# Row norms by a Gram matrix, rows by halves, and the first expert pair's mixing weights by matrix products

### Which function is being tuned?

```python
# hyperbolic feed-forward: plin(x, w, b) = expmap0(logmap0(x) @ w + b); logmap0 clamps the row norm
ff = plin(plin(xm, w_f1, b_f1), w_f2, b_f2)
x  = mobius_add(residual, expmap0(g_mlp * logmap0(ff)))
# experts: cw is zero but for the 8 chosen ones of a token
def body(acc, ws):
    wg, wu, wdn, cw = ws
    hmid = jax.nn.silu(x @ wg) * (x @ wu)
    return (acc + cw[:, None] * (hmid @ wdn), None)
```

### Which lines change?

- **Gram form.** The fold now makes `G = w_f1 @ w_f1.T`, `w_f1 @ w_f2` and `w_f1 @ b_f1` in one set of products. The norm of the inner row becomes `r*r*(u.T G u) + 2*r*(u.(w_f1 b_f1)) + |b_f1|^2`: two products with G, a multiplication by `u` of each half on VectorE, sums over features by products with ones, and one column more in the fold's products. The inner rows, their scaling and their squares go.
- **Rows by halves.** The output projection's rows, the gating and the sums of squares are issued for four tiles at a time; the first half's clamp moves into the attention loop. The products for the inner sums that GpSimd made go to VectorE, and of the scaling by the last factor VectorE keeps 2 of 8 tiles.
- **Mixing.** The first two pairs' wide weights come from products of a broadcast column of the table with the identity, 64 columns each, and no wide copies are made. The first pair goes ahead of the table; the second pair comes after the first unit of the loop, whose first step is peeled.
- **After the loop.** Each half of the tokens goes on as soon as its own last expert product is there.

```diff
...
@@ -73,8 +73,7 @@
     RING = 4
     WS = 4
     LAG = 3
-    F1_BANKS = (7, 2, 3, 0, 1, 6)
-    XY_POOL = 3
...
-        w_f2 = sb("w_f2", [P, KF, D])
+        FW = sb("FW", [P, KF, 2 * D + 1])
+        GF = sb("GF", [P, 3 * D + 2])
...
-        fold = BIG1[:, 1, 2 * FF:2 * FF + 2 * D].rearrange("p (i n) -> p i n", i=2)
+        gram, fold1, bsq = GF[:, 0:D], GF[:, 2 * D + 1:3 * D + 1], GF[:, 3 * D + 1:3 * D + 2]
+        fold0_g = GF[:, D:2 * D + 1]
+        F2_BANKS = (4, 5, 0)
+        def f2_of(t, c0=0, c1=D):
+            return PS[:, F2_BANKS[t // 3], t % 3 * (D + 4) + c0:t % 3 * (D + 4) + c1]
         ringw = BIG1[:, 0, 0:RING * 3 * P].rearrange("p (s k n) -> p s k n", s=RING, k=3)
...
@@ -331,12 +332,11 @@
             sp.wait_ge(sem("values_mm"), B * NH // 4)
             load(w2, a["L1_cond_W2"], "ld_w2")
-            sp.wait_ge(sem("sqf_ready"), NT)
...
@@ -405,11 +405,6 @@
             pool.wait_ge(sem("ar_ready"), NT)
             G.memset(low, 0.0).then_inc(sem("low_zero"), 1)
-            for k, src in enumerate((xt, x1)):
-                pool.wait_ge(sem("wv_ready"), k + 1)
-                G.tensor_tensor(tmp[:, 0:XY_POOL, :], src[:, 0:XY_POOL, :], wv[:, 0:XY_POOL, :], ALU.mult)\
-                    .then_inc(sem("xy_made"), 1)
...
@@ -600,27 +595,27 @@
             transposed(u, "oh_ready", 0, "ohT_mm")
             wo(0)
-            pe.wait_ge(sem("ld_f1"), 32)
-            for i, src in enumerate((w_f1, b_f1)):
-                for k in range(KF):
-                    m = T.transpose(PS[:, 4 + i, k * P:(k + 1) * P], src[:, k * P:(k + 1) * P], ident[:, :])
+            pe.wait_ge(sem("ld_f1"), 16)
+            for k in range(KF):
+                m = T.transpose(PS[:, 4, k * P:(k + 1) * P], w_f1[:, k * P:(k + 1) * P], ident[:, :])
             m.then_inc(sem("foldT_mm"), 1)
...
-            pe.wait_ge(sem("ld_f2"), 32)
-            for i in range(2):
-                for k in range(KF):
-                    m = T.matmul(PS[:, 0, i * D:(i + 1) * D], foldT[:, i, k, :], w_f2[:, k, :],
-                                 start=(k == 0), stop=(k == KF - 1))
+            pe.wait_ge(sem("ld_f2"), 48)
+            for k in range(KF):
+                T.matmul(PS[:, 0, 0:2 * D + 1], FW[:, k, 0:D], FW[:, k, :], start=(k == 0), stop=(k == KF - 1))
+            for k in range(KF):
+                m = T.matmul(PS[:, 0, 2 * D + 1:3 * D + 2], FW[:, k, 2 * D:2 * D + 1].to_broadcast([P, P]),
+                             FW[:, k, D:2 * D + 1], start=(k == 0), stop=(k == KF - 1))
             m.then_inc(sem("fold_mm"), 1)
@@ -636,33 +631,29 @@
             for n in range(2):
                 transposed(u, "u2_ready", n, "u2T_mm", 4)
+            pe.wait_ge(sem("fold_ready"), 1)
             pe.wait_ge(sem("low_ready"), 1)
             pe.wait_ge(sem("wqT_ready"), 1)
+            for n in range(2):
+                pe.wait_ge(sem(("uT_ready", "uT_second")[n]), 4)
+                T.matmul(PS[:, 2 + n, :], gram, uT[:, n * HALF:(n + 1) * HALF], start=True, stop=True)\
+                    .then_inc(sem("y_mm"), 1)
+            row_norms(1)
+            for t in range(NT):
+                if t % 4 == 0:
+                    pe.wait_ge(sem("z_ready"), t // 4 + 1)
+                m = T.matmul(PS[:, 7, t:t + 1], SQ[:, TOK + t * P:TOK + (t + 1) * P], ones[:, 0:1],
+                             start=True, stop=True)
+            m.then_inc(sem("sums_mm"), 1)
+            for t in range(NT):
+                m = T.matmul(f2_of(t, 0, D + 1), uT[:, t * P:(t + 1) * P], fold0_g, start=True, stop=True)
+                if t in (2, 5, 7):
+                    m.then_inc(sem("f2_mm"), 1)
             for k in range(4):
                 m = T.transpose(PS[:, 6, k * P:(k + 1) * P], low[:, k, :, :].rearrange("p b r -> p (b r)"),
                                 ident[:, :])
             m.then_inc(sem("lowT_mm"), 1)
-            pe.wait_ge(sem("fold_ready"), 1)
-            for t in range(NT):
-                if t % 4 == 0:
-                    pe.wait_ge(sem(("uT_ready", "uT_second")[t // 4]), 4)
-                m = T.matmul(PS[:, 4 + t // 4, (t % 4) * P:(t % 4 + 1) * P], uT[:, t * P:(t + 1) * P], fold[:, 0, :],
-                             start=True, stop=True)
-                if t % 4 == 3:
-                    m.then_inc(sem("f2_mm"), 1)
-            for t in range(NT):
-                if t == 0:
-                    row_norms(1)
-                if F1_BANKS[t % len(F1_BANKS)] == 1:
-                    pe.wait_ge(sem("nu_read"), 2)
-                if F1_BANKS[t % len(F1_BANKS)] == 6:
-                    pe.wait_ge(sem("lowT_ready"), 1)
-                if t >= len(F1_BANKS):
-                    pe.wait_ge(sem("f1_raw"), t - len(F1_BANKS) + 1)
-                T.matmul(PS[:, F1_BANKS[t % len(F1_BANKS)], :], uT[:, t * P:(t + 1) * P], w_f1[:, :],
-                         start=True, stop=True).then_inc(sem("f1_mm"), 1)
...
@@ -733,20 +724,33 @@
-            def mixing(turn, src, parts):
+            def mixing(turn, experts):
                 for n in range(2):
-                    if turn < 2:
-                        pe.wait_ge(sem("cw_ready"), 1 + turn * (n + 1))
+                    pe.wait_ge(sem("cw_ready"), 1)
                     if turn > 0:
-                        pe.wait_ge(sem("cwT_ready"), 2 * turn + n)
+                        pe.wait_ge(sem("cwT_ready"), 2 * turn - 1 + n)
                     for t in range(HT):
-                        m = T.transpose(PS[0:parts, 6 + n, t * P:(t + 1) * P], src[:, HT * n + t, :], ident[:, :])
+                        c = slice(t * P, (t + 1) * P)
+                        if experts is None:
+                            m = T.transpose(PS[0:NE, 6 + n, c], tmp[:, HT * n + t, 0:NE], ident[:, :])
+                        else:
+                            for i, e in enumerate(experts):
+                                m = T.matmul(PS[64 * i:64 * i + 64, 6 + n, c],
+                                             tmp[:, HT * n + t, e:e + 1].to_broadcast([P, 64]), ident[:, :],
+                                             start=True, stop=True)
                     m.then_inc(sem("cwT_mm"), 1)
-            mixing(0, tmp[:, :, 0:NE], NE)
-            for i in range(SPREAD):
-                mixing(1 + i, repeated[i].rearrange("p t e k -> p t (e k)"), P)
-            with pe.Fori(0, UNITS // STEP - 1) as it:
+            mixing(0, (0, 1))
+            mixing(1, None)
+            for k in range(STEP):
+                if (k + LAG) % 2 == 0:
+                    pe.wait_ge(sem("w_split"), (k + LAG) // 2 + 1)
+                gate_up(k + LAG + 2, (k + LAG) % 2, (k + LAG) // 2 % WS)
+                down(k + 2, k % 4, k % 2, k // 2 % WS)
+                if k == 0:
+                    mixing(2, (2, 3))
+            with pe.Fori(1, UNITS // STEP - 1) as it:
                 for k in range(STEP):
                     if (k + LAG) % 2 == 0:
...
-            pe.wait_ge(sem("x1T_ready"), 2)
             pe.wait_ge(sem("eff_ready"), 2)
             for b in range(B):
+                if b % 2 == 0:
+                    pe.wait_ge(sem("x1T_ready"), b // 2 + 1)
...
-            def projected(k):
-                A.activation(table_scratch[:, :], magic_neg[:, :], ACT.Tanh)
-                tile_squares(ar, 0, 18, "sqar_ready", ready=("ar_ready", NT * k + 1))
-                act.wait_ge(sem("wv_ready"), k + 1)
-                for t in range(NT):
+            def row_sums(k, n):
+                for t in range(HT * n, HT * n + HT):
+                    act.wait_ge(sem("ar_ready"), NT * k + t + 1)
+                    A.activation(SQ[:, t * D:(t + 1) * D], ar[:, t, :], ACT.Square, accum_out=st[:, 18, t:t + 1])\
+                        .then_inc(sem("sqar_ready"), 1)
+            def gated_sums(k, n):
+                act.wait_ge(sem("wv_ready"), 2 * k + n + 1)
+                for t in range(HT * n, HT * n + HT):
                     A.activation(SQ[:, TOK + t * D:TOK + (t + 1) * D], wv[:, t, :], ACT.Square,
                                  accum_out=st[:, 19, t:t + 1]).then_inc(sem("sqwv_ready"), 1)
-                act.wait_ge(sem("xy_made"), k + 1)
-                for t in range(XY_POOL):
-                    A.activation(SQ[:, 2 * TOK + t * D:2 * TOK + (t + 1) * D], tmp[:, t, :], ACT.Copy,
-                                 accum_out=st[:, 17, t:t + 1]).then_inc(sem("sqwv_ready"), 1)
+            def angles(k):
...
+            def scaled(k):
                 act.wait_ge(sem("gyro_ready"), 2 * k + 1)
-                for t in range(HT, NT):
+                for t in range(SCALED, NT):
...
-            for i in range(2):
-                copy_out(foldT[:, i].rearrange("p k n -> p (k n)"), 4 + i, "foldT_mm", 1, "foldT_ready")
+            act.wait_ge(sem("foldT_mm"), 1)
+            A.activation(FW[:, :, 0:D], PS[:, 4, :].rearrange("p (k n) -> p k n", k=KF), ACT.Copy)\
+                .then_inc(sem("foldT_ready"), 1)
+            A.activation(table_scratch[:, :], magic_neg[:, :], ACT.Tanh)
```

(198 more changed lines are left out.)

4 lines of the change are left out of this document (removed).

### Where does the old version spend its time?

How to read it: one execution, slowest core, us unless ns; L and a number is a source line. 1 busy time by engine, 2 the same in 40 slices (tenths; PEclk the granted TensorE clock), 3 DMA queues, 4 the chain that set the end, 5 groups by cost and what they waited for, 6 DMA issues and landing times.

```text
span 369.7 us, 5521 instructions
## 1 busy us (share of the span) xinstructions
PE 299.7 (81%) x1516; PEld 221.7 (60%) x1516; DVE 288.3 (78%) x753; ACT 204.8 (55%) x389; POOL 65.4 (18%) x67
## 2 busy tenths in 40 slices
PE   4888889998599871495999999999999997692036
PEld 4555556654599830453788888888888884430025
DVE  4989935566789498679699999999989895558991
ACT  3222667885472258653666666666666653249820
POOL 6000549100010001201022222232222230000100
PEclk9966559999765596578899999999999998888558
DMA  5700000002300003000699877876777700000001
GB/s 142 205 8 2 0 0 2 3 2 63 167 0 3 0 0 86 1 0 2 158 224 200 190 174 185 178 175 164 165 182 179 155 2 0 0 0 0 0 1 59
DMA packets 34083, 28.42 MB, mean 77 GB/s; under 512 B 20419, under 2 KB 29647, under 8 KB 33936
## 3 DMA queue, kind: packets, MB, share of 16 engines
q1 hardware_dynamic: 34064, 28.19, 32.1%
HBM read 27.39 MB, written 0.79 MB: 76 GB/s over the span
## 4 chain that ended last, share of the span: by engine, by line
PE 57%; DVE 33%; ACT 5%; issue 3%; DMA 1%; DVEq 0%; ACTq 0%
PE PS L699 34%; PE PS L538 4%; PE PS L510 3%; DVE pmax L1638 2%; PE PS L525 2%; PE PS L813 2%; PE PS L798 2%; PE PS L470 1%; DVE BIG L1484 1%; PE PS L743 1%; ACT SQ L918 1%; ACT pexp L905 1%; DVE BIG L1326 1%; DMA xt<-in_x_dram 1%; DVE nh L1296 1%
## 5 line engine op out<-in xcount | busy, mean ns | idle before, releaser
L699 PE MATMUL PS<-hTs,wsplit 128*128 128x512 f32 x384 | 99.1, 393 | 0.0
L699 PEld LDWEIGHTS PS<-hTs,wsplit 128*128 128x128 f32 x384 | 71.9, 188 | 18.3 <-issue 0.8
L977 ACT ACTIVATE SQ<-PS 128x512 f32<-128x512 f32 (+1 forms) x66 | 39.4, 597 | 36.3 <-PE PS L699 34.3
L699 PE MATMUL PS<-qkT,wsplit 128*128 128x512 f32 x192 | 55.4, 398 | 1.0 <-DVE qkT L1590 1.0
L418 POOL TENSOR_TENSOR wsplit<-BIG,wsplit 128x384 fp32r<-128x384 f32 x32 | 32.9, 1028 | 121.8 <-ACT wsplit L1007 112.9
L1508 DVE TENSOR_TENSOR PS<-SQ,PS 128x512 f32<-128x512 f32 x62 | 42.9, 693 | 7.4 <-PE PS L699 7.1
L984 ACT ACTIVATE qkT<-PS 128x512 fp32r<-128x512 f32 x62 | 37.1, 598 | 15.1 <-DVE PS L1596 14.8
L1590 DVE TENSOR_TENSOR qkT<-PS,qkT 128x512 fp32r<-128x512 f32 x62 | 42.6, 687 | 2.4 <-ACT qkT L984 0.7
L1596 DVE TENSOR_TENSOR PS<-PS,BIG 128x512 f32<-128x512 f32 x62 | 42.8, 690 | 0.0
L699 PEld LDWEIGHTS PS<-qkT,wsplit 128*128 128x128 f32 x192 | 35.8, 188 | 10.4 <-DVE qkT L1590 2.3
L905 ACT ACTIVATE pexp<-PS 128x1024 f32<-128x1024 f32 x32 | 31.0, 1022 | 10.2 <-PE PS L525 10.1
(11 more groups left out here) (334 smaller groups left out, 501.6 us busy)
## 6 DMA issues: line engine op xcount, KB each, us to landing
BIG<-cw_dram SPq DMA_DIRECT2D x60, 256.0 KB, 4.0
BIG<-in_L_cond_W_dram SPq DMA_DIRECT2D x1, 2048.0 KB, 9.0
BIG<-in_L_ffn_We_gate_dram SPq DMA_DIRECT2D x32, 64.0 KB, 3.3
BIG<-in_L_ffn_We_up_dram SPq DMA_DIRECT2D x32, 64.0 KB, 3.1
BIG<-in_L_ffn_We_down_dram SPq DMA_DIRECT2D x32, 64.0 KB, 2.9
xt<-in_x_dram SPq DMA_DIRECT2D x1, 512.0 KB, 3.9
w_f<-in_L_cond_w_f_dram SPq DMA_DIRECT2D x2, 256.0 KB, 4.0
out_dram<-pexp SPq DMA_DIRECT2D x2, 256.0 KB, 2.4
```

The lines of the kernel that those rows point to most:

```text
L699: m = T.matmul(dst, w[:, cw_, 0:n], x[:, cx, :], start=(start and i == 0), stop=(stop and i == 2), skip_group_check=skip)
L977: A.activation(sil[0:m, par, :], PS[0:m, par, :], ACT.Silu).then_inc(sem("silu_done"), 1)
```

### What were the times without the change?

| | |
|---|---|
| time before, median of 3 runs | 370.75 us (370.45 to 371.22) |
| the profiled execution | 372.22 us, its span 369.7 us |
| busy: TensorE, VectorE, ScalarE | 299.7, 288.3, 204.8 us |
| granted clock of TensorE, mean | 0.843 of full speed |
| granted clock at 101 to 121, 121 to 140, 174 to 180, 180 to 300 us | 0.59, 0.82, 0.59, 1.00 |
| TensorE busy in 180 to 300 us | 120.00 of 120.00 us |
| chain of waits, by engine | TensorE 57%, VectorE 33%, ScalarE 5% |
| one VectorE pass over half the tokens (128x512) | 0.69 us |

### What was predicted before the run?

The prediction took three stretches of a serial chain and the start of a TensorE-bound loop to be touched; 0.3 + 4.2 + 0.6 - 2.0 + 2.7 = 5.8 us faster gave 365.0 us, range 361.8 to 368.0 us.

### Faster or slower?

The edit saved 1.6% of the run time.

| | before | after |
|---|---|---|
| time, median of 4 runs | 370.60 us (369.36 to 371.22) | 364.22 us (363.85 to 365.17) |
| ratio of the times, 95% interval | | 0.9836 (0.9804 to 0.9868) |
| span of the profiled execution | 369.7 us | 361.8 us |
| granted clock of TensorE, mean | 0.843 | 0.854 |

The change is 6.1 us faster by the ratio (0.0164 of 370.6 us), inside the forecast range. The two profiled spans differ by 7.9 us. The profile before is of one of its kernel's longer executions (29 of 31 timed ones had spans of 366.3 to 369.3 us at mean clocks of 0.850 to 0.865), and the profile after is like its kernel's other runs (361.8 to 363.0 us, 0.850 to 0.854).

The account below looks back on a forecast made before the run.

Parts of the forecast that it names:

- Gram form: Between the second norm's transposes and the inner row's clamp: G products replace eight scalings and a square of 7.96 us, 4.2 us gained.
- Rows by halves: Ahead of and behind the second norm: 0.9 us in all, 0.3 us at the first use and 0.6 us afterwards.
- Mixing: Start of the TensorE-bound loop: products replace two turns of transposes, with no idle time to hide them, 2.0 us lost.
- After the loop: Behind the loop: half of 3.68 us of adapter products and a VectorE pass move ahead, a maximum shortens, 2.7 us gained.
- the wider fold: TensorE ahead of the adapter products: 16 passes of 193 columns on average, not 128, start those products 0.5 to 2 us later.
- The second gated addition: Between the inner row's clamp and the mixing: working by halves, with the 2-of-8 split, gives 0.6 us.
- the sums and the fold: In the stretch before the clamp: named among what replaces the scalings and square, without a length.
- the first unit: At the start of the expert loop: it would be ready earlier than before; no size given.
- The pairs of column halves: In the mixing: the broadcast products, two passes each, were expected to overlap; if they did not, they would cost 5 us.
- The forecast's three pieces: Behind the loop: half of 3.68 us of adapter products, a VectorE pass of 0.7 us and a maximum of 0.7 us.
- the maximum: Behind the loop: one maximum of 0.7 us counted as gained.

### Why was the prediction right in the total and wrong in the shares?

The forecast was 5.8 us faster, 365.0 us in a range of 361.8 to 368.0; measured were 364.22 us and a ratio of 0.9836 (0.9804 to 0.9868). The kernel is faster because three serial stretches got shorter, each shown with its part alone on the kernel before: the Gram form by 2.7 us (ratio 0.9928), the rows by halves by 2.1 us (0.9943), and the halves after the loop by 2.6 us (0.9930). The mixing took back 1.4 us (1.0039). The four ratios multiply to 0.9841, the whole change measured 0.9836; each has an interval about 0.005 wide. No single part is the cause; the Gram form is the largest by its median, and its lead over the other two is within the noise.

- **Rows by halves: forecast 0.9 us, measured 2.1 alone (1.3 to 3.0). The step that failed** was that the wider fold would hold TensorE's 32 small adapter products ahead of the second norm back by 0.5 to 2 us and so swallow the 1.5 us that VectorE gains there. In the changed kernel the products started a quarter of a microsecond later (105.11 against 104.86). They end at about 120.4 and the transposes of the second norm start there, 1.4 us earlier than before, where 0.3 was forecast. The bound was the right one, and still nearly all fitted under it: before, TensorE had waited 1.53 us at that place, and nearly all of that wait was won. The columns were not the error. The old fold held TensorE for 2.44 us at a granted clock of 0.72, the wider one for 2.77 us at 0.95; time multiplied by clock is 1.5 times as much, and so are the columns (3088 against 2048). At 0.72 the wider fold would by this estimate have started the adapter products 1.2 us later and left the 0.3 us of the forecast, so the rest of the 1.4 us is owed to a clock that the forecast did not reckon with. All three profiles with the wider fold ran it at 0.93 to 0.97 and all five with the old one at 0.62 to 0.74; why is not shown. The 2.1 us timed with the halves alone do not bear on this step, since that kernel keeps the old fold. The second gated addition gave less than the 0.6 us forecast: in the profile after, the lead over the profile before grows from 4.36 us at the clamp of the inner row to 4.70 at the mixing.
- **Gram form: forecast 4.2 us, measured 2.7 alone (1.7 to 3.7). The term was too large.** The inner rows' VectorE loop of 7.96 us went, as said. But the chain that came in its place is TensorE's: 3.75 us of products with G, 1.84 of row norms, 1.79 of sums and 2.69 of folds before the last group, one behind the other, and VectorE's eight steps wait behind the folds. The forecast named the sums and the fold without a length. From the transposes of the second norm to the clamp the chain is 14.4 us long in all three profiles that have it, where 4.2 us less than the 17.4 before would be 13.2. The 17.4 also hold a low stretch of the clock: the old fold products took 3.29 us there, and 1.94 to 2.00 in two profiles with the old form in which the stretch is 16.0 and 16.1 us long. So by the traces the form is worth 1.6 to 3.0 us.
- **The two errors cancelled, by luck.** The clamp started at 134.67 us, where about 135 was forecast (139.03 less 0.3 and 4.2 is 134.5). By the two profiles 1.4 us of the lead were there at the transposes and 2.9 came behind them, and not 0.3 and 4.2, and both sizes hang on the clock as said.
- **Mixing: forecast 2.0 us lost, 1.4 us measured alone (0.5 to 2.4).** The reason given holds: TensorE has no idle time in the loop (busy for 120.00 of 120.00 us in 180 to 300 us). From the mixing's start to the loop's end it takes 136.5 us with the transposes and 138.4 us with the products, both on the kernel before and in the changed kernel. That the first unit would be ready earlier is not seen in the changed kernel: its last products start 6.61 us after the mixing began, and 6.65 with the old mixing put back. The pairs of column halves did overlap: 32 passes over 128 columns took 1.97 us, 62 ns a pass, where the fold's eight full-width passes over 257 columns took 2.04 us, 127 ns for 128 columns, at a granted clock of 1.00 and 0.95. By the Trainium skill, page "TensorEngine Tiling (Array Packing)", section "Key Properties", tiles can load weights and multiply in parallel; the trace agrees, with a factor of about two.
- **After the loop: forecast 2.7 us by overlap, measured 2.6 alone (1.7 to 3.5), but the overlap is 1.75 us.** The forecast's three pieces, 1.84, 0.7 and 0.7 us, add to 3.2 and not to 2.7, and the 1.84 is half of adapter products that ran at the low clock. From the loop's end to the first maximum the old order takes 7.58 us at the full clock and the new one 5.83. The first pieces, half of the adapter's first products and a VectorE pass that no longer stand behind the loop, are worth 1.5 us: these products end 1.98 us after the loop in place of 3.49. The step that failed is the maximum: taking it behind each half's sum was counted as 0.7 us. It is worth 0.2, because now only the first half's product stands ahead of a chain of four VectorE passes of 0.7 us (0.88 + 2.8 us), where both halves' products stood ahead of three (1.83 + 2.1 us).
- **What the forecast left out: the clock after the loop.** The profile before had two low stretches there, in the adapter's first products (3.68 us, 1.98 at the full clock) and the quantized ones (7.12 us, 5.42 at the full clock); the profile after had neither. That is 3.4 us of the 7.9 us between the two spans, and with the overlap it makes up the 5.1 us by which the lead grew after the loop. The medians differ by less: the profile before has a mean clock of 0.843, where 29 of 31 timed executions had 0.850 to 0.865. How much of the 6.1 us between the kernels is the clock's is not shown.

What stays open: why the clock falls where it does. An idle gap of 1.5 us ahead of the adapter products that follow the loop is no sufficient cause, since a kernel with the same gap ran them at 1.00; three others with the gap ran them low, and none of the three kernels without it did. Filling the gap moved the low stretch to the quantized products, and the time, 0.9971 (0.9940 to 1.0003), was not told apart from before. By the Trainium skill, page "TensorE: Matmul & The Clock Gate", Part 1, the gate follows how busy TensorE was of late and looks in windows that run freely, so that where it changes differs from run to run. The runs agree: 31 executions of the one kernel before had mean clocks from 0.843 to 0.865, and the quantized products, the same code in all eight kernels profiled, took 5.42 us in three, 7.11 or 7.12 in four and 8.43 in one.

### What carries over to other kernels?

An engine's wait ahead of a shared stretch is the most that work in front of it can win; read that wait first, and then how far the added work delays the stretch, with the granted clock at which the row for it was taken: here the columns foretold the work and the clock took most of the delay back. Replacing a loop on one engine by a shorter computation is worth the length of the new chain against the old one, so add up the new chain on every engine that it crosses: here it went from VectorE to TensorE and kept 14.4 of 16.0 to 17.4 us. When a profile of before and one of after differ by more than the medians, compare the granted clock stage by stage before giving the difference to the change.

### What was not expected of the hardware?

The low clock after the loop moved about between kernels that are alike there. With the rows by halves alone, whose order after the loop is the old one, the adapter products ran at a mean clock of 0.54 (windows of TensorE: from and to, length and busy time, granted clock):

```profile
309.70:316.40 6.70, 6.65 (x18) 0.54 0.00 0
321.00:326.40 5.40, 5.33 (x13) 1.00 0.00 0
```

The adapter products of both steps took 6.7 us there and 3.8 us in the kernel with the Gram form alone, and the quantized products behind them were at the full clock. So these 18 passes shift a profile by up to 2.9 us with nothing changed in them, as much as any one part of the change is worth.
